# The GELUs of the next tile queued on ScalarE ahead of the closing layer norm

**Trace summary.** One profiled execution on the slowest core, in us unless ns is written; L12 is line 12 of the kernel. 1 busy time (PEld: TensorE's weight loads), 2 busy tenths in 40 slices (PEclk: granted clock), 3 DMA queues, 4 the chain that ended last, 5 costly groups with the idle time before them and its releaser, 6 DMA issues.

```text
span 3830.6 us, 41566 instructions; the slowest of 8 cores (3807.3 to 3830.6 us)
## 1 busy us (share of the span) xinstructions
PE 2793.4 (73%) x14421; PEld 1239.4 (32%) x14609; DVE 1163.8 (30%) x2200; ACT 1651.4 (43%) x1969; POOL 338.0 (9%) x447
## 2 busy tenths in 40 slices
PE   5777587677587678677677673575688788787886
PEld 3422122222123222123222111232455455555554
DVE  3453443453443453443453432233000000000000
ACT  0047544537544537544547683254233332333333
POOL 1001110101110110100110111112100000000000
PEclk9889888889898889888889897787999899899998
DMA  5200000000000000100000002875611101101100
GB/s 78 34 6 9 25 12 9 13 19 9 25 12 9 21 14 6 28 9 9 25 9 6 25 9 78 179 235 183 116 43 31 53 28 34 50 28 34 50 28 23
DMA packets 71689, 154.60 MB, mean 40 GB/s; under 512 B 9760, under 2 KB 34496, under 8 KB 69440
## 3 DMA queue, kind: packets, MB, share of 16 engines
q0 software_dynamic: 34784, 100.96, 10.9%
q1 hardware_dynamic: 36704, 50.98, 4.7%
HBM read 134.88 MB, written 50.59 MB: 48 GB/s over the span
## 4 chain that ended last, share of the span: by engine, by line
PE 56%; DVE 13%; issue 10%; ACT 10%; DMA 9%; POOL 1%; DVEq 0%; ACTq 0%; POOLq 0%; SPq 0%
PE ps L1232 11%; PE ps L1274 11%; PE ps L816 10%; ACT arena L771 7%; PE ps L741 6%; DVE rowf L690 3%; PE ps L376 3%; DMA arena<-x 3%; PE ps L952 3%; PE ps L386 3%; DVE rowf L689 2%; DMA arena<-w 2%; PE ps L569 2%; PE ps L559 2%; PE ps L433 1%
## 5 line engine op out<-in xcount | busy, mean ns | idle before, releaser
L771 ACT ACTIVATE arena<-ps,cbt 128x1024 bf16<-128x1024 f32 x896 | 977.2, 1113 | 637.3 <-PE ps L741 635.4
L816 PE MATMUL ps<-arena 128*65 128x512 bf16 x2304 | 750.8, 409 | 304.6 <-DVE arena L797 171.9
L1232 PE MATMUL ps<-arena 128*128 128x256 bf16 x4096 | 550.4, 279 | 186.5 <-ACT arena L1260 168.1
L1274 PE MATMUL ps<-arena 128*128 128x512 bf16 x1932 | 521.4, 387 | 25.0 <-DMA arena<-w 18.5
L1232 PEld LDWEIGHTS ps<-arena 128*128 128x128 bf16 x4096 | 408.7, 100 | 356.3 <-issue 201.0
L1260 ACT ACTIVATE arena<-ps,b1f 128x256 bf16<-128x256 f32 x512 | 237.9, 474 | 611.6 <-PE ps L1274 610.9
L741 PE MATMUL ps<-arena 64*128 64x512 bf16 x2304 | 474.7, 410 | 0.0
L816 PEld LDWEIGHTS ps<-arena 128*65 128x65 bf16 x2304 | 185.9, 114 | 587.9 <-issue 559.6
L1304 DVE SCALAR_TENSOR_TENSOR arena<-ps,arena 128x512 f32<-128x512 f32 x64 | 40.4, 687 | 1048.4 <-PE ps L1284 1048.4
L787 ACT ACTIVATE arena<-ps,cbt 128x1024 bf16<-128x1024 f32 (+3 forms) x256 | 200.0, 793 | 332.0 <-PE ps L741 331.7
L741 PEld LDWEIGHTS ps<-arena 64*128 64x128 bf16 x2304 | 110.8, 93 | 519.4 <-issue 519.3
(11 more groups left out here) (98 smaller groups left out, 1783.0 us busy)
## 6 DMA issues: line engine op xcount, KB each, us to landing
rb<-r_s POOLq DMA_DIRECT2D x64, 256.0 KB, 3.4
arena<-x SPq DMA_DIRECT2D x8, 2048.0 KB, 10.9
x_s<-arena POOLq DMA_DIRECT2D x8, 2048.0 KB, 8.4
arena<-x_s SPq DMA_DIRECT2D x16, 1024.0 KB, 6.3
out<-arena POOLq DMA_DIRECT2D x16, 1024.0 KB, 8.3
arena<-x POOLq DMA_DIRECT2D x16, 512.0 KB, 7.5
attn_s<-arena POOLq DMA_DIRECT2D x8, 1024.0 KB, 5.3
arena<-attn_s SPq DMA_DIRECT2D x64, 128.0 KB, 11.4
```

Of the source, the lines that this page charges most:

```text
L771: return sc.activation(Pb, quad, AF.Exp, bias=cbcol, scale=0.125)
L816: r = t.matmul(PS[0:65, 3072 + 512 * hh : 3584 + 512 * hh], va[:, 65 * (NKT * hh + j) : 65 * (NKT * hh + j) + 65], Pb[:, 512 * hh : 512 * ...
L1232: r = t.matmul(bank(bki)[:, 0:TGC], w1sb[:, FF * fc + 128 * hc : FF * fc + 128 * hc + 128], x2Tt[:, TGC * fc : TGC * fc + TGC], start=(fc ...
L1274: r = t.matmul(bank(2 + 2 * tc + oh), htile[:, 128 * tc : 128 * tc + 128], w2sb[:, 1024 * hc + 512 * oh : 1024 * hc + 512 * oh + 512], sta ...
```

**Starting point.**

- time, median of 2 runs: 3888.32 us (3834.66 and 3941.99)
- the profiled execution's own time: 3832.27 us
- its span, slowest core: 3830.6 us (cores 3807.3 to 3830.6)
- TensorE matmuls busy: 2793.4 us, 73%
- ScalarE busy: 1651.4 us, 43%
- VectorE busy: 1163.8 us, 30%
- share of the chain that ended last: TensorE f1 (L1232), f2 (L1274): 11%, 11%
- GELU (L1260): 512 instructions, 474 ns each, 237.9 us

**Task.**

```python
x = _layernorm(x + attn(x, ...), axis=-1)          # causal attention, 16 heads of 64
def _L0_ffn_ref(x, w1, b1, w2, b2):                # 1024 -> 4096 -> 1024
    h = jax.nn.gelu(jnp.einsum('bse,eh->bsh', x, w1) + b1, approximate=False)
    return jnp.einsum('bsh,he->bse', h, w2) + b2
x = _layernorm(x + _L0_ffn_ref(x, ...), axis=-1)
```

**Change tried.** In the kernel before, the GELU of chunk u is added at the top of loop turn u, so the GELU of chunk 0 of a group stands on ScalarE behind the whole layer norm of the group before. Now the GELUs go through a queue as f1 does: those of chunks 0 to 3 are added ahead of the loop, and that of chunk u+4 right after f2 of chunk u, which reads the same tile of h. In turn 31 of a group this place is ahead of the layer norm's operations. So at each of the 15 boundaries between groups, the GELUs of chunks 0 to 3 of the next group stand ahead of the layer norm on ScalarE, and that of chunk 4 behind it. TensorE's order, the buffers and all dependencies stay.

```diff
+    f1ops = {}
...
-        return sch.add("pe", em_f1, tuple(deps1), f"f1_{g}.{hc}")
+        op = sch.add("pe", em_f1, tuple(deps1), f"f1_{g}.{hc}")
+        f1ops[ui] = op
+        return op
+
+    def mk_gelu(ui):
+        g, hc = ui // 32, ui % 32
+        hb = ui % 4
+        htile = bf(C_h + hb * TGC, TGC)
+        gl = sch.add(
+            "act",
+            lambda hc=hc, hb=hb, htile=htile: sc.activation(
+                htile, bank(F1BANKS[hb])[:, 0:TGC], AF.Gelu, bias=b1f[:, hc : hc + 1]
+            ),
+            (f1ops[ui], h_user[hb]) + ((eb1,) if ui == 0 else ()),
+            f"gelu{g}.{hc}",
+        )
+        gelu_bank[hb] = gl
+        return gl
...
+    glq = [mk_gelu(0), mk_gelu(1), mk_gelu(2), mk_gelu(3)]
...
-        mm1 = f1q[0]
-        gl = sch.add(
...
-        gelu_bank[hb] = gl
-        f1q.pop(0)
+        mm1 = f1q.pop(0)
+        gl = glq.pop(0)
...
         h_user[hb] = mm2
+        if ui + 4 < NUC:
+            glq.append(mk_gelu(ui + 4))
```

**After the run.** Faster: a run takes 3.5% less time than it did.

| | before | after |
|---|---|---|
| time, median | 3851.98 us, 10 runs (3822.94 to 3975.14) | 3706.47 us, 11 runs (3698.42 to 3825.99) |
| span of the slowest core, profiled | 3830.6 us | 3699.4 us |
| mean granted TensorE clock of that core | 0.879 | 0.893 |
| TensorE matmuls busy | 2793.4 us, 73% | 2783.7 us, 75% |
| ScalarE busy | 1651.4 us | 1651.0 us |

The ratio of the times is 0.9654, with a 95% interval of 0.9613 to 0.9694; of the 3830.6 us of the profile before that is 133 us, and the two profiled spans differ by 131.2 us. (Some executions of every kernel here are longer because part of the chip was granted less clock; the ratios, and the times given for the experiments, leave them out.)

A forecast was written before the change was run, and what follows sets the result against it. TensorE was taken to set the pace inside a group and stand still at 15 boundaries; 104 us of moved work plus up to 23 us from restarts gave 104 to 127 us, so 3835 us became 3720 us, range 3690 to 3775.

The forecast's parts named there:

- The main cause: At each of 15 group boundaries, four chunks' TensorE work runs in the wait: 7.0 us each, 104 us in all.
- the second term: First chunk after the long wait, 3.30 us for 1.74, may no longer run slowly: up to 1.56 us a boundary, 23 us.
- f2 of chunk 0 would lose about 2 us: At a boundary, f2 of chunk 0 needs its banks emptied by VectorE, so TensorE stays idle about 2 us.
- the layer norm would still set the end: Layer norm holds the GELU of chunk 4 until 3055.3, so f1 of chunk 8 starts at about 3055.9.
- One rival: Short waits leave TensorE at half speed, pieces in the gap take double: 78 us gain; no chance of its own given.
- the denser work would pull the granted clock down to 0.89: Over the whole stage, clock falls from 0.99 to about 0.89, eating 115 us, leaving 3835 us; no separate chance given.

**Why the prediction was right.**

The change puts the first four GELUs of the next group ahead of the layer norm on ScalarE, and the kernel went from 3852 to 3706 us (ratio 0.9654, 0.9613 to 0.9694). The forecast was 3720 us, 3690 to 3775.

**The main cause.** TensorE runs four chunks of its work, 7.0 us, inside a stretch of unchanged length at each of 15 boundaries, in which it stood still for 11.2 us before: 104 us of the 127.1 us that the stage gained between the ends of its first and its sixteenth, last group. In the changed kernel TensorE takes up steady work 12.19 us after a group's last matmuls (those of the bias) begin, before it was 12.18 us. Its idle time for the GELU fell from 168.1 to 30.1 us, and 28.8 us of waiting for VectorE to empty the banks of f2 are new. With TensorE alone held back until the layer norm's end, and the new order on ScalarE kept, the kernel took 3805 to 3808 us, 0.9936 of before. 27.8 of the 127.1 us stayed, since f1 then starts 1.8 us earlier, ahead of the load of the GELU's table and the first GELU; the rest of the gain needs TensorE to work during the layer norm. With two GELUs ahead in place of four, the groups became 3.50 us shorter, where two chunks are 3.47 us, and the kernel took 0.9864 of before.

**The clock, the second term.** The forecast gave up to 23 us for restarts that would no longer be slow: in the kernel before the first chunk behind the wait took 3.30 us in place of 1.74. Of the 127.1 us that the stage gained, 15 x 4 x 1.737 = 104.2 us are moved work (21 chunks inside a group of before took 36.47 us, 1.737 each), which leaves 22.9 us. Before, every one of the 15 restarts ran for two to four pieces (f1 or f2 of a chunk) slowly, at a granted clock of 0.51 where it was read, which is the 1.2 GHz level, and cost 1.5 to 2.9 us (groups of 69.3 to 70.7 us, where 67.8 would do without it); the mean group took 70.04 us, 2.2 us too much. After, five of 15 did on the slowest core, at 1.7 us each, and three to five on each of the eight. That makes 15 x 2.2 - 5 x 1.7 = 24.5 us. The kernel before with 80 unused matmuls in the wait, which moves no work, lost its slow restart at 11 of 15 boundaries and gained 24.7 us over the same stretch. The step was put as a "may", and its upper size of 23 us came out by luck in part: it took all slow restarts as gone, at the 1.56 us that one boundary showed; what happened was that two thirds of them went, at a mean of 2.2 us, and the two errors cancel. The Trainium skill, "TensorE: Matmul & The Clock Gate", section "What's actually happening", says that the default state of the array is throttled and activity releases it; the traces agree, with a mean of 0.68 in one of the long waits, 0.51 behind it and 1.00 after two to four pieces of work.

**What stays of the wait.** It was forecast that f2 of chunk 0 would lose about 2 us to VectorE emptying the banks and that the layer norm would still set the end. Measured: 1.88 us, and 2.06 us for the GELU of chunk 4. With each Square of the layer norm done twice the restart came 2.14 us later and the stage took 50.0 us longer, 32 of it by the later restart and 17 by ten more slow restarts, so the layer norm ends last as forecast. The chain is the Squares, the small operations between ScalarE and VectorE, a table load, Ln and Exp, the scalings (2.37 us) and the load of the GELU's table (1.28 us). The Trainium skill, "ScalarE: Activation LUTs", section "What ACT_TABLE_LOAD costs", gives about 1283 ns for the load, which the trace has too, and adds 1380 ns of drain; in this trace the load starts 0.02 us behind the last scaling's end and the GELU 0.01 us behind the load, so no drain shows.

**The ways to less gain.** One rival was that TensorE would run all of the moved work at half speed (78 us of gain). That happened nowhere, and in part now and then: in the changed kernel one boundary of 15 on the slowest core, and one to five on each of the eight, had a slow stretch of two to four pieces between the two waits. On the slowest core it cost nothing, because the second wait shrank from 2.06 to 0.38 us and the group took the same 60.9 us; at the first boundary of two other cores it outlasted the wait and cost 0.7 us. That the denser work would pull the granted clock down to 0.89 for the whole stage did not come: it is 1.00 inside a group, as before, and 0.99 over the stage, against 0.91 before with its long waits.

**What was left out.** 4.2 us of the difference of the two profiled spans lie ahead of the first boundary, where nothing was changed. They lie within the spread between cores: the end of the first group falls between 2740 and 2763 us on the cores of before and between 2737 and 2760 us on those of after, with the same mean. The forecast of 3720 us was 115 us below before, the middle of its own sum of 104 to 127 us; the upper end was the right one.

**What to carry to other kernels.**

When an engine that is not the bottleneck has a long serial tail at the end of a tile, look at its queue for short operations of the next tile that stand behind the tail; the gain is the bottleneck's work that they release (3.50 us a boundary for two chunks here, about 7 for four). Here four GELUs, one for each buffer of h, went ahead of the tail; more were not tried. Count that work, not the length of the wait, and then look whether the wait's own length is still set by the same tail. A TensorE wait of some microseconds can cost a slow restart beside its length (1.7 to 2.2 us each in the mean here), so the price of one boundary is best read from start to start of a mark that recurs in each tile.

**What the runs showed of the hardware.**

- Two idle stretches of 1.88 and 2.06 us with 6.25 us of matmuls between them still led to a slow stretch at 6 of 15 boundaries on one core (five behind the second, one between the two). One idle stretch of 2.31 us behind 8.9 us of dense matmuls did so at 4 of 15, idle stretches of 1.88 and 4.21 us, with the layer norm lengthened, at all 15 of one core, one of 11.15 us in the kernel before at all 15. The same instructions with the same wait can go either way.
- A slow stretch that falls ahead of another wait is free as long as it fits into it: the wait behind it gets shorter by as much (2.06 to 0.38 us). One of four pieces used up the wait and cost 0.7 us.
- The load of an activation table takes 1.28 us and starts 0.02 us behind the instruction ahead of it; the GELU follows 0.01 us behind the load.
- Groups of before took about 69.4 and 70.5 us in turn, mostly with two slow pieces and with three or four behind the wait, although the work is the same and the wait differs by 0.35 us at most. Why they alternate stays open.
